# Four long VectorE instructions of a fused four-layer kernel, divided into parts

### What was edited?

Each of the four long instructions becomes a run of parts with no wait between them; the semaphore is raised by the last part. The parts cover the same elements with the same arithmetic: 512 elements a partition each.

```diff
@@ stage_conv
-            dve.tensor_scalar(t[:, :], t[:, :], MAGIC, MAGIC + 255.0, ALU.add, ALU.min).then_inc(round_ready, 1)
+            for i in range(R * W // SEG):
+                part = t[:, i * SEG:(i + 1) * SEG]
+                last = dve.tensor_scalar(part, part, MAGIC, MAGIC + 255.0, ALU.add, ALU.min)
+            last.then_inc(round_ready, 1)
@@ stage_dct
-            dve.scalar_tensor_tensor(x3t[:, u, :, :].rearrange("p c n -> p (c n)"), y[:, u, :, :].rearrange("p c n -> p (c n)"), MAGIC,
-                                     x[:, n % XB, :, :].rearrange("p c n -> p (c n)"), ALU.subtract, ALU.add).then_inc(x_free, 1)
+            for j in range(NC4):
+                last = dve.scalar_tensor_tensor(x3t[:, u, j, :], y[:, u, j, :], MAGIC, x[:, n % XB, j, :], ALU.subtract, ALU.add)
+            last.then_inc(x_free, 1)
...
-                dve.tensor_scalar(y[:, n % 2, :, :].rearrange("p c n -> p (c n)"), y[:, n % 2, :, :].rearrange("p c n -> p (c n)"),
-                                  -128.0, 127.0, ALU.max, ALU.min).then_inc(y_clipped, 1)
+                for j in range(NC4):
+                    last = dve.tensor_scalar(y[:, n % 2, j, :], y[:, n % 2, j, :], -128.0, 127.0, ALU.max, ALU.min)
+                last.then_inc(y_clipped, 1)
@@ Attention
+MS = 4
...
-                dve.tensor_tensor(M[:, :, :, :, :].rearrange("p a s n d -> p n a s d"), self.G[w % 2][:, :, :, :].rearrange("p n a (s d) -> p n a s d", s=2),
-                                  weights.rearrange("p (n a s d) -> p n a s d", a=CORNERS, s=1, d=1).broadcast_to([P, GATHERS, CORNERS, 2, HD]), ALU.mult).then_inc(self.samples_used, 1)
+                for part in range(MS):
+                    r = slice(part * GATHERS // MS, (part + 1) * GATHERS // MS)
+                    last = dve.tensor_tensor(M[:, :, :, r, :].rearrange("p a s n d -> p n a s d"), self.G[w % 2][:, r, :, :].rearrange("p n a (s d) -> p n a s d", s=2),
+                                             weights.rearrange("p (n a s d) -> p n a s d", a=CORNERS, s=1, d=1)[:, r].broadcast_to([P, GATHERS // MS, CORNERS, 2, HD]), ALU.mult)
+                last.then_inc(self.samples_used, 1)
```

### What did one profiled run look like?

One profiled execution on the slowest core, in us unless ns is written; L12 is line 12 of the kernel. 1 busy time (PEld: TensorE's weight loads), 2 busy tenths in 40 slices (PEclk: granted clock), 3 DMA queues, 4 the chain that ended last, 5 costly groups with the idle time before them and its releaser, 6 DMA issues. The chain is left out here.

```text
span 25317.6 us, 343722 instructions
## 1 busy us (share of the span) xinstructions
PE 19762.4 (78%) x119756; PEld 16440.8 (65%) x119756; DVE 16493.8 (65%) x29201; ACT 11390.1 (45%) x28980; POOL 17700.9 (70%) x16455
## 2 busy tenths in 40 slices
PE   2677977688777986679777887779867897778878
PEld 1566765676656775667656766567746676567767
DVE  6677557665677656775676656776567656766563
ACT  2344444544444444444445444444445444454442
POOL 0677777777777777777777777777777767777720
PEclk9879988899878998799888998799977998789999
DMA  6736665476646776466645766467664776457667
GB/s 197 193 109 205 199 192 134 130 229 194 179 123 175 214 205 157 115 206 205 184 125 144 226 197 178 121 184 212 200 149 116 216 209 171 130 156 226 201 196 226
DMA packets 2409563, 4511.69 MB, mean 178 GB/s; under 512 B 569345, under 2 KB 1603073, under 8 KB 2259585
## 3 DMA queue, kind: packets, MB, share of 16 engines
q1 hardware_dynamic: 1882224, 3395.74, 44.8%
q0 software_dynamic: 525312, 1076.89, 17.0%
q10 hardware_dynamic: 272, 16.78, 0.2%
HBM read 2908.00 MB, written 1596.46 MB: 178 GB/s over the span
## 5 line engine op out<-in xcount | busy, mean ns | idle before, releaser
L1245 POOL DMA_INDIRECT at_G<-table,at_idxg x16416 | 17586.9, 1071 | 6134.5 <-issue 4956.4
L1294 ACT ACTIVATE at_E<-at_S,at_mx 128x64 f32<-128x64 f32 x16384 | 4057.7, 334 | 1679.6 <-DVE at_mx L1403 1671.9
L1438 DVE SCALAR_TENSOR_TENSOR at_x<-kc_attention,kc_pb,at_x 128x256 f32<-128x256 f32 x1024 | 495.1, 483 | 5732.2 <-PE kc_attention L1375 5517.2
L1350 PE MATMUL kc_attention<-kc_ident,at_M 128*128 128x128 f32 x16384 | 2806.3, 342 | 1737.1 <-DVE at_M L1411 1737.0
L1350 PEld LDWEIGHTS kc_attention<-kc_ident,at_M 128*128 128x128 f32 x16384 | 2641.8, 252 | 1910.3 <-issue 1891.7
L1341 PE MATMUL kc_attention<-at_vals,at_PT 128*128 128x68 f32 x16384 | 2341.2, 303 | 913.4 <-DVE at_S L1395 684.7
L1341 PEld LDWEIGHTS kc_attention<-at_vals,at_PT 128*128 128x128 f32 x16384 | 2274.5, 220 | 1074.8 <-issue 700.4
L1300 ACT ACTIVATE at_KM<-kc_attention,kc_headmask 128x256 f32<-128x256 f32 x4096 | 1605.3, 475 | 2830.8 <-PE kc_attention L1350 2830.6
L1411 DVE TENSOR_TENSOR at_M<-at_G,at_wtsc 128x2048 f32<-128x2048 f32 x1024 | 2342.2, 2287 | 699.6 <-DMA at_G<-table,at_idxg 626.3
L366 PE MATMUL kc_ring<-kc_wkv,tb_xn 128*128 128x256 f32 x9216 | 2259.1, 393 | 330.6 <-DVE tb_T L382 273.0
L1365 PE MATMUL kc_attention<-at_KM,at_Qm 128*128 128x256 f32 x8192 | 2213.3, 418 | 204.3 <-ACT at_KM L1300 203.2
(11 more groups left out here) (228 smaller groups left out, 29736.2 us busy)
## 6 DMA issues: line engine op xcount, KB each, us to landing
table<-tb_T SPq DMA_DIRECT2D x2304, 256.0 KB
pl_mt<-pool_matrices SPq DMA_DIRECT2D x576, 596.0 KB
at_G<-table,at_idxg POOLq DMA_INDIRECT x16416
cv_xr<-x_padded SPq DMA_DIRECT2D x288, 640.0 KB
st_x<-in_x SPq DMA_DIRECT2D x288, 512.0 KB, 6.8
tb_x<-in_x SPq DMA_DIRECT2D x288, 512.0 KB, 7.8
x<-cv_x SPq DMA_DIRECT2D x288, 512.0 KB
dc_x<-x SPq DMA_DIRECT2D x576, 256.0 KB, 3.9
```

The costliest lines, as they stand in the source:

```text
L1245: pool.indirect_dma_start(self.G[n % 2][:, i, :, :].rearrange("p a c -> p (a c)"), None, entries, bass.IndirectOffsetOnAxis(ap=self.idxg[n ...
L1294: last = act.activation(self.E[:, p, h, p2, :], self.S[:, p, h, p2, :], ACT.Exp, bias=self.mx[:, i:i + 1])
L1350: mm = pe.matmul(self.kt_ps[:, p * P:(p + 1) * P], self.M[:, corner, 0, p * 2 * HEADS:(p + 1) * 2 * HEADS, :].rearrange("p n d -> p (n d)" ...
```

### What were the times without the change?

| | |
|---|---|
| median of 3 runs | 25308.91 us (25289.75 to 25325.66) |
| span of the profiled execution | 25317.6 us (no other time is listed for it) |
| busy: GpSimd, TensorE, VectorE, ScalarE | 70%, 78%, 65%, 45% of the span |
| mean granted TensorE clock | 0.883 |
| gathers | 16416 |
| sample products | 1024 |

### Did it help?

The edit saved 1.3% of the run time.

The changed kernel takes 24,970.16 us (median of 4 runs, 24,936.06 to 25,071.75), the kernel before 25,299.33 on the same chip (4 runs, 25,268.64 to 25,325.66): a ratio of 0.9872 with an interval from 0.9847 to 0.9896, 329 us less. The forecast was 25,120, 190 less, with a range from 24,880 to 25,290. The same kernel, run again later beside others, gave a ratio of 0.9852 (0.9828 to 0.9876) and a difference of 354 us.

What follows compares the result with a forecast made beforehand. GpSimd's gathers, held up by long VectorE instructions, were the engine to watch, filling 22543 of 25318 us. Terms: -412 + 140 + 85 + 17 = -170 us, lowered to -190: 25,120 us, range 24,880 to 25,290.

Steps and rivals of the forecast that it cites:

- the forecast's own band: Whole kernel: a change of -100 to -290 us, given chance 0.52.
- more than that: Rival: TensorE stays at the higher clock in the DCT stage, or VectorE's extra work is covered; 24,900 to 25,010 us; chance 0.22.
- the recovered wait: Product's wait for gathers, 626 us: shorter holds give back 412 us in all.
- The mechanism: Gathers beside divided VectorE instructions: one part alone holds a gather, which gets in between parts; mean falls from 1071 to near 1000 ns.
- The DCT step: DCT stage: 2.4 us saved a group exceed the 2.2 us waited, so the wait goes: 302 us over eight passes.
- the step behind it: Conv stage: two thirds of gathers' excess come back, 80 us; of 168 us scattered elsewhere, 30 us.
- The price: VectorE's longer runs: 225 us for products, 137 for stage instructions; 140 and 85 on the path, 17 after the last group.
- 0.62: Share of groups paying for VectorE's longer product, the middle between 0.50 and 0.74; same share given to the stage instructions.
- of 17 us: After the last group, where no gather runs: rounding +0.45 x 16 = 7 us, DCT 0.62 x 16 = 10 us.
- About nothing: Rival: all of VectorE's 362 us and the 17 lie on the path; -33 us, 25,275; chance 0.13.
- The gathers don't get in: Rival: VectorE keeps hold through a run of parts, gathers wait for the last; +280 us, 25,590; chance 0.08.
- The joints don't overlap: Rival: each VectorE part costs its full duration; +58 us, 25,365; chance 0.05.

Runs made afterwards that it cites:

- the stages alone: Only rounding, clip and final sum divided, sample product whole, against the kernel before: 25,049.23 us, ratio 0.9877.
- the product alone: Only the sample product divided, in four; rounding, clip and final sum whole, against the kernel before: 25,014.04 us, ratio 0.9858.
- the idle statistic: Changed kernel plus one unread VectorE statistic of 512 elements ahead of each divided product: 25,425.36 us, 1.0037 of the kernel before.
- the half release in the old order: Changed kernel with TensorE's first eight corner sums released after the product's first half, VectorE's order unchanged: 25,155.09 us, 0.9936 of the kernel before.
- the last order: Product-in-two kernel with reciprocal and normalized output moved ahead of the values' corner sums and background steps: 24,466.35 us, 0.9658 of the kernel before.

### Why the forecast held, and where it was off

The time lies within the range, but not in the forecast's own band: -329 us is past its -290, where the rival "more than that" begins. The recovered wait was put 160 us too low.

*The mechanism* was right step by step. A part holds a gather only to its own end, but for 24 gathers of 1,246; the product takes 2.505 us where 2.51 was worked out; gathers at 986 ns against "near 1000"; the DCT stage's wait is below a quarter (310 to 9 us); GpSimd's wait for the product rose.

*The term that was mis-sized* is the recovered wait: 412 us were summed, 572 came (626.3 - 54.1). The DCT step was right, 302 forecast and 301 found (310 - 9). What fell short is the step behind it, "two thirds of that, 10 us of the 19.5 waited, come back: 80 us. Of the other 626 - 458 = 168 us, scattered, I take 30". In conv and the stretch ahead of it 120 of 124 us came back, in table and pool 92 of 131, behind conv all 22. I had weighed each stage's saving by itself; but GpSimd's lead carries over from one stretch to the next, and the trace shows it. Take the time from the end of a group's last gather to its product, in the fourth pass (own reading). In the kernel before it falls from 9.1 us at group 2 to 1.7 at group 9, and product 10 then waits 10.7 us for its gathers: that is the longest of the three waits of the earlier trace rows, which were weighed by conv's own gathers. In the changed kernel it grows, from 10.6 us to 12.7, and product 10 doesn't wait. With the stages alone, the product whole, it falls as before (9.4 to 1.7, a wait of 10.1); with the product alone it grows (10.6 to 12.7). Over all passes the stages alone took 27 us off conv's 34 but nothing off the 90 ahead of it; the product alone took all of those.

*The price* came out as the sum had it, for reasons that cancel. The scalar forms were cheaper: clip 0.25 and rounding 0.30 us a run against 0.36 and 0.45, since a part takes 429 to 433 ns, not 459; with the final sum's 0.22 (0.26 forecast) 98 us beside the gathers against 137. So 304 us of VectorE's time came in place of 362, but a larger share was paid: 572 - 328 = 244 us by the spans, where the sum had 242 (140 + 85 + 17). How much larger than 0.62 it really is stays open: by the profile of the later run, from the first product to the last, 575 - 373 = 202 us were paid, and the idle statistic gives 0.62 to 0.75. After the last group a rounding in the chain takes 1.69 us against 1.41:

```profile
23937.55 1.68 DVE cv_t L480 x5
23946.51 1.69 DVE cv_t L480 x5
```

so +0.27 against the 0.45 forecast; of 17 us some 4 came (from the last product to the end 1,124 us against 1,120).

*The rivals.* "More than that" had the right time, 24,900 to 25,010, but its reason carries little. The DCT stretch's granted clock rose from 0.84 to 0.87, and TensorE needs 7 us less there out of 24 gained. Over the whole span, though, it is busy 19,755.8 us against 19,762.4 before, so a faster TensorE can't make up 328 us. VectorE's work was not covered either (the idle statistic cost 440). "About nothing", 25,275, falls with the time. "The gathers don't get in" falls with the gather of 0.95 us inside the divided product, the 24 held ones aside. "The joints don't overlap" falls too: by full durations the product would take 2.75 us; it takes 2.505. The Trainium skill, "VectorE: DVE Perf Modes", The DRAIN you can't avoid, has the next operation start only when the pipe is empty, but excepts one that is not held. The trace agrees with the exception: four parts of 0.687 us take 2.505.

*Still open:* why the half release in the old order lost more (638 us of waiting for the normalized output) than it gained (473). That the output came last is shown; why it came later still is not. Why the granted clock behind the last product is lower in some executions is not shown. And how much of the last order's gain is the corner sums' and how much the background steps', no run tells.

### What carries over to other kernels?

An instruction that keeps another engine off costs twice, and only the first is in its own row; look for durations on the other engine that end a fixed time after it, then cut it into as few parts as let the other in: here all four instructions in two parts recovered 499 of 626 us, and the product in four parts cost more than it added. A division is paid at every joint but repaid only where the held engine is late, so two cuts that free the same wait don't add. When that wait is gone, look at what the in-order engines do between a result and the one who waits for it: moving 1.5 us of sums that nobody needed yet, and about 1 us of background work with them, was worth 413 us on top of the divisions, about as much as the best of these had brought (425 and 457).

### What did the runs show of the hardware that was not expected?

- A joint between two parts costs 0.07 us of VectorE for parts of 256, 512 and 1024 elements alike (2.287, 2.357, 2.505, 2.766 us for one to eight parts).
- What holds a gather is not VectorE being busy. Beside the product, with two inputs in SBUF, a gather waits for the part's end; beside a statistic of the same 0.68 us over one input it took 0.95 us. 1024 such statistics left the gathers' mean at 989 ns against 986. One input alone is not what frees it: the clip, also over one, holds gathers.
- A gather is nearly always held by one part, but 24 of the 1,246 that start inside a divided product, 0.03 to 0.14 us ahead of the next part's start, end 0.82 to 0.83 us after the last part.
- Behind the last product the same kernel took 1,124 us at a granted clock of 0.90 and 1,241 at 0.81: executions of one kernel differ by more than some of the edits here are worth.
- A 512-element scalar part took 429 ns in the conv stage and 433 in the DCT stage where the row of a like form said 459.
